# Graph attention by sorting: seeds kept as table rows, q's maximum taken through TensorE, one set of denominators, and a new order of every engine

### What does this kernel compute?

```python
def reference(x, adj, wq, wk, bm):      # x: (32, 512, 1024) f32, adj: (512, 512)
    h = jnp.maximum(_layernorm(x, axis=-1), 0.0)
    q = jnp.einsum('c,bcn->bn', wq, h)
    k = jnp.einsum('c,bcn->bn', wk, h)
    scores = q[:, None, :] + k[:, :, None]
    scores = jnp.where(scores > 0, scores, 0.01 * scores)
    att = jax.nn.softmax(scores, axis=-1)
    agg = jnp.einsum('bcn,bmn->bcm', h, att)
    out = jnp.einsum('oc,bcm->bom', adj, agg) + bm[None, :, None]
    return x + jax.nn.relu(out)
```

### What was edited?

- The seeds of both directions are copied by ScalarE into row 0 of the table buffer (`seed_rows`). The sorted rows are loaded at an offset of half a table row (`after`), so that the table of N + 1 rows is the buffer itself and sum i goes to row i + 1: 15 sums rather than 16, the last row of the table is written by a DMA of its own (`write_last_row`), and the separate first row goes away.
- The maximum of q is no longer a reduction over the row of 1024 elements: VectorE takes the maximum of 8 in each partition, TensorE spreads the 128 maxima into psC, and VectorE reduces those.
- `denominators` ran once for each four gathered tiles, and now runs once for all eight, in four separate steps.
- The order of the steps in a period is another on every engine.

```diff
-        tb = sb("tb", [P, NT, TW], f32)
+        tb_room = sb("tb", [P, NT * TW + RW], f32)
...
+        tb = tb_room[:, 0:NT * TW].rearrange("p (j c) -> p j c", j=NT)
+
+        after = tb_room[:, RW:RW + NT * TW].rearrange("p (j c) -> p j c", j=NT)
+        row0_halves = tb[:, 0, :].rearrange("p (s c) -> p s c", s=2)
 
...
+        SUMS = 2 * NT - 1
+
+        def after_done(b, j):
+            return b * SUMS + max(1, 2 * j)
 
         def before_done(b, j):
-            return b * 2 * NT + max(1, 2 * j)
-
-        def after_done(b, j):
-            return b * 2 * NT + min(2 * j + 3, 2 * NT)
-
...
             def write_table(b, i):
-                sp.wait_ge(s_ch, after_done(b, 2 * i + 1))
+                sp.wait_ge(s_ch, before_done(b, 2 * i))
                 sp.wait_ge(s_df, b + 1)
                 if b >= 2:
                     sp.wait_ge(s_gat[0], 64 * (b - 1))
                     sp.wait_ge(s_gat[1], 64 * (b - 1))
-                sp.dma_start(rows_of(tab[b % 2], 1)[:, 2 * i:2 * i + 2, :], tb[:, 2 * i:2 * i + 2, :])\
+                sp.dma_start(rows_of(tab[b % 2])[:, 2 * i:2 * i + 2, :], tb[:, 2 * i:2 * i + 2, :])\
                   .then_inc(s_tabw[i], 16)
 
-            def write_row0(b):
-                sp.wait_ge(s_r0, b + 1)
-                sp.wait_ge(s_Dr, b + 1)
-                sp.dma_start(tab[b % 2][0:1, RW:TW], row0[:, :]).then_inc(s_row0, 16)
+            def write_last_row(b):
+                sp.wait_ge(s_ch, before_done(b, NT - 1))
+                sp.wait_ge(s_df, b + 1)
+                if b >= 2:
+                    sp.wait_ge(s_gat[0], 64 * (b - 1))
+                    sp.wait_ge(s_gat[1], 64 * (b - 1))
+                sp.dma_start(tab[b % 2][N:N + 1, 0:RW], after[P - 1:P, NT - 1, RW:TW]).then_inc(s_last, 16)
 
             def load_sorted(b, i):
                 for t in range(NT):
                     sp.wait_ge(s_scat[t], 16 * (b + 1))
                 if b >= 1:
+
                     sp.wait_ge(s_tabw[i], 16 * b)
-                sp.dma_start(tb[:, 2 * i:2 * i + 2, RW:TW], rows_of(ysort, 0)[:, 2 * i:2 * i + 2, :])\
+                    if i < 3:
+                        sp.wait_ge(s_tabw[i + 1], 16 * b)
+                    else:
+                        sp.wait_ge(s_last, 16 * b)
+                sp.dma_start(after[:, 2 * i:2 * i + 2, RW:TW], rows_of(ysort)[:, 2 * i:2 * i + 2, :])\
                   .then_inc(s_rel[i], 16)
 
...
             for k in PERIODS:
+                if is_batch(k - 1):
+                    for i in range(1, 3):
+                        write_table(k - 1, i)
+                if is_batch(k - 2):
+                    store(k - 2, 0)
+                if is_batch(k - 1):
+                    write_table(k - 1, 3)
+                    write_last_row(k - 1)
+                if is_batch(k - 2):
+                    store(k - 2, 1)
+                if is_batch(k + 2):
+                    for i in range(2, 4):
+                        next_x(k + 2, i)
                 if is_batch(k):
                     for i in range(0, 4):
                         load_sorted(k, i)
                     for i in range(0, 2):
                         next_x(k + 3, i)
                 if is_batch(k):
+                    write_table(k, 0)
...
             def weight_columns(b):
                 pool.wait_ge(s_ws, 4 * b + 4)
                 pool.wait_ge(s_Dr, b + 1)
-                nc.gpsimd.tensor_tensor(tb[:, :, 0], wsums[:, 1, :], dcol[:, 0:1].broadcast_to([P, NT]), ALU.add)
-                nc.gpsimd.tensor_tensor(tb[:, :, RW], wsums[:, 0, :], dcol[:, 1:2].broadcast_to([P, NT]), ALU.add)\
-                  .then_inc(s_df, 1)
+                nc.gpsimd.tensor_tensor(after[:, :, RW], wsums[:, 1, :], dcol[:, 0:1].broadcast_to([P, NT]), ALU.add)
+                nc.gpsimd.tensor_tensor(tb[:, 1:NT, RW], wsums[:, 0, 0:NT - 1], dcol[:, 1:2].broadcast_to([P, NT - 1]),
+                                        ALU.add).then_inc(s_df, 1)
 
...
                 if t == 0:
                     for i in range(4):
                         pool.wait_ge(s_tabw[i], 16 * (b + 1))
-                    pool.wait_ge(s_row0, 16 * (b + 1))
+                    pool.wait_ge(s_last, 16 * (b + 1))
                     pool.wait_ge(s_ri, b + 1)
                     if b >= 1:
                         pool.wait_ge(s_T, GROUPS * b)
@@ -405,27 +428,25 @@
                   .then_inc(s_gat[t // 4], 16)
 
             for k in PERIODS:
-                if is_batch(k + 1):
-                    for i in range(0, 4):
+                if is_batch(k - 1):
+                    gather(k - 1, 7)
+                if is_batch(k + 2):
+                    inverse_root(k + 2)
+                if is_batch(k):
+                    weight_prefix(k)
+                    weight_columns(k)
+                if is_batch(k + 1):
+                    for i in range(0, 6):
                         scatter(k + 1, i)
                 if is_batch(k):
-                    for i in range(0, 4):
+                    for i in range(0, 5):
                         gather(k, i)
                 if is_batch(k + 1):
-                    scatter(k + 1, 4)
-                if is_batch(k):
-                    gather(k, 4)
-                if is_batch(k + 1):
-                    for i in range(5, 8):
+                    for i in range(6, 8):
                         scatter(k + 1, i)
                 if is_batch(k):
-                    for i in range(5, 8):
+                    for i in range(5, 7):
                         gather(k, i)
-                if is_batch(k + 3):
-                    inverse_root(k + 3)
-                if is_batch(k + 1):
-                    weight_prefix(k + 1)
-                    weight_columns(k + 1)
 
...
-            def first_row(b):
+            def seed_rows(b):
                 act.wait_ge(s_C, NT * (b + 1))
                 if b >= 1:
-                    act.wait_ge(s_row0, 16 * b)
-                nc.scalar.activation(row0[:, 1:O + 1], psC[0:1, 1, :], ACT.Copy).then_inc(s_r0, 1)
+                    act.wait_ge(s_tabw[0], 16 * b)
+                nc.scalar.activation(row0_halves[:, :, 1:O + 1], psC[:, :, :], ACT.Copy).then_inc(s_seed, 1)
 
             def weight_seeds_out(b):
                 act.wait_ge(s_D, b + 1)
                 if b >= 1:
                     act.wait_ge(s_df, b)
-                    act.wait_ge(s_row0, 16 * b)
+                    act.wait_ge(s_tabw[0], 16 * b)
                 nc.scalar.activation(dcol[:, :], psT[:, 0, 0:2], ACT.Copy)
-                nc.scalar.activation(row0[:, 0:1], psT[0:1, 0, 1:2], ACT.Copy).then_inc(s_Dr, 1)
+                nc.scalar.activation(row0_halves[:, :, 0], psT[:, 0, 0:2], ACT.Copy).then_inc(s_Dr, 1)
 
...
-                act.wait_ge(s_den, 2 * b + t // 4 + 1)
+                act.wait_ge(s_den, b + 1)
...
-            def q_and_k(b):
+            def k_columns(b):
+                dve.wait_ge(s_ev, NT * (b + 1))
+                nc.vector.tensor_scalar(kcol[:, b % 2, :], yst[:, :, U2C], qk_scale[:, 1:2], None, ALU.mult)\
+                  .then_inc(s_kc, 1)
+
+            def q_maxima(b):
+                dve.wait_ge(s_ev, NT * (b + 1))
+                if b >= 1:
+                    dve.wait_ge(s_qx, b)
+                nc.vector.reduce_max(colmax[:, :], yst[:, :, QC], AX.X).then_inc(s_cm, 1)
+
+            def q_maximum(b):
+                dve.wait_ge(s_qx, b + 1)
+                if b >= 1:
+                    dve.wait_ge(s_nb, b)
+                nc.vector.reduce_max(qmax[:, :], psC[:, 0, 0:P], AX.X).then_inc(s_qm, 1)
+
+            def minus_maximum(b):
+                dve.wait_ge(s_qm, b + 1)
+                nc.vector.tensor_scalar(nb[:, b % 2, :], mq_scale[:, :], qmax[:, :], None, ALU.mult).then_inc(s_nb, 1)
+
+            def z_columns(b):
                 i = b % 2
-                dve.wait_ge(s_ev, NT * (b + 1))
-                nc.vector.tensor_scalar(kcol[:, i, :], yst[:, :, U2C], qk_scale[:, 1:2], None, ALU.mult)\
-                  .then_inc(s_kc, 1)
-                dve.wait_ge(s_qrow, 2 * b + 2)
-                nc.vector.reduce_max(qmax[:, :], qrow[:, :], AX.X).then_inc(s_qm, 1)
-                dve.wait_ge(s_qm, b + 1)
-                nc.vector.tensor_scalar(nb[:, i, :], mq_scale[:, :], qmax[:, :], None, ALU.mult).then_inc(s_nb, 1)
+                dve.wait_ge(s_kc, b + 1)
                 dve.wait_ge(s_nb, b + 1)
                 nc.vector.tensor_scalar(zcol[:, i, :], kcol[:, i, :], nb[:, i, 0:1], Z_CAP / (1.0 - SLOPE),
                                         ALU.subtract, ALU.min).then_inc(s_z, 1)
...
-            def denominators(b, h):
-                at = slice(4 * h, 4 * h + 4)
-                n = 2 * (2 * b + h)
-                r = rcol[:, b % 4, at]
-                dve.wait_ge(s_gat[h], 64 * (b + 1))
+            def scaled_weights(b):
+                for h in range(2):
+                    dve.wait_ge(s_gat[h], 64 * (b + 1))
                 dve.wait_ge(s_r, b + 1)
```

(315 more changed lines are left out.)

203 lines of the change are left out of this document (37 added, 166 removed).

### What does the profiler show before the change?

One profiled execution on the slowest core, in us unless ns is written; L12 is line 12 of the kernel. 1 busy time (PEld: TensorE's weight loads), 2 busy tenths in 40 slices (PEclk: granted clock), 3 DMA queues, 4 the chain that ended last, 5 costly groups with the idle time before them and its releaser, 6 DMA issues.

```text
span 1765.1 us, 27537 instructions
## 1 busy us (share of the span) xinstructions
PE 1438.6 (82%) x8592; PEld 1008.2 (57%) x8592; DVE 1467.9 (83%) x2747; ACT 1350.2 (76%) x2341; POOL 798.7 (45%) x1015
## 2 busy tenths in 40 slices
PE   4888889888878888888988788888878988888843
PEld 3555666655566555566656566655556656556522
DVE  5769888889878889898888888888978888988764
ACT  3678777878877778787788778877877878887753
POOL 2344444554435554344545344555434555444341
PEclk9999899998889998899999889989888989888965
DMA  6267888998888988898998889998878998987776
GB/s 250 97 242 287 315 322 295 354 337 308 319 312 303 347 316 316 313 348 299 327 357 312 324 305 362 322 317 322 324 294 308 344 322 315 332 323 304 267 285 269
DMA packets 150117, 543.48 MB, mean 308 GB/s; under 512 B 18098, under 2 KB 18098, under 8 KB 133588
## 3 DMA queue, kind: packets, MB, share of 16 engines
q1 hardware_dynamic: 90756, 338.27, 50.9%
q0 software_dynamic: 57344, 202.93, 32.5%
q10 hardware_dynamic: 1872, 0.53, 0.2%
HBM read 271.59 MB, written 270.08 MB: 307 GB/s over the span
## 4 chain that ended last, share of the span: by engine, by line
PE 27%; POOL 20%; issue 19%; DMA 17%; DVE 10%; ACT 5%; POOLq 0%; SPq 0%; ACTq 0%; DVEq 0%
PE psY L959 16%; DMA gat<-tab,ri 11%; POOL gat L403 11%; POOL ysort L392 8%; PE psC L977 7%; PE psT L999 4%; DVE junk_d L685 2%; DMA tb<-ysort 2%; DMA ysort<-yst,rank 2%; ACT junk_a L491 2%; DVE qmax L672 1%; ACT yst L527 1%; DVE tb L753 1%; DVE x_sb L737 1%; DVE tb L764 1%
## 5 line engine op out<-in xcount | busy, mean ns | idle before, releaser
L959 PE MATMUL psY<-w_sb,h_sb 128*128 128x257 f16 x6144 | 744.7, 284 | 90.7 <-ACT yst L527 86.6
L959 PEld LDWEIGHTS psY<-w_sb,h_sb 128*128 128x128 f16 x6144 | 619.1, 102 | 222.8 <-ACT yst L527 95.6
L977 PE MATMUL psC<-yst,mask 128*128 128x512 f32 x1024 | 492.4, 637 | 12.4 <-ACT mask L514 12.4
L392 POOL DMA_INDIRECT ysort<-yst,rank x256 | 292.9, 1144 | 398.2 <-DVE rank L703 334.9
L977 PEld LDWEIGHTS psC<-yst,mask 128*128 128x128 f32 x1024 | 207.9, 209 | 255.5 <-issue 244.2
L403 POOL DMA_INDIRECT gat<-tab,ri x256 | 276.7, 1081 | 118.1 <-issue 71.2
L999 PE MATMUL psT<-ident,gat 128*128 128x128 f32 x1024 | 190.0, 330 | 171.0 <-DVE x_sb L737 143.0
L685 DVE SCALAR_TENSOR_TENSOR junk_d<-qrow,yst,tie 128x1024 int8<-128x1024 f32 x256 | 318.6, 1282 | 0.0
L491 ACT ACTIVATE junk_a<-qrow,kcol,qk_scale 128x1024 int8<-128x1024 f32 x256 | 314.0, 1228 | 0.0
L519 ACT ACTIVATE gat<-gat,bco 128x512 f32<-128x512 f32 x256 | 173.0, 715 | 160.7 <-DVE bco L723 160.5
L999 PEld LDWEIGHTS psT<-ident,gat 128*128 128x128 f32 x1024 | 140.3, 168 | 221.9 <-issue 190.8
(11 more groups left out here) (87 smaller groups left out, 992.4 us busy)
## 6 DMA issues: line engine op xcount, KB each, us to landing
tab<-tb SPq DMA_DIRECT2D x128, 1032.0 KB, 7.6
tb<-ysort SPq DMA_DIRECT2D x128, 516.0 KB, 8.2
x_sb<-in_x_dram SPq DMA_DIRECT2D x128, 512.0 KB, 5.1
out_dram<-x_sb SPq DMA_DIRECT2D x128, 512.0 KB, 8.7
ysort<-yst,rank POOLq DMA_INDIRECT x256, 5.2
gat<-tab,ri POOLq DMA_INDIRECT x256, 6.0
gat<-in_adj_dram SPq DMA_DIRECT2D x4, 256.0 KB, 9.3
tab<-row SPq DMA_DIRECT2D x32, 2.0 KB
```

What stands on the lines that cost most here:

```text
L392: nc.gpsimd.indirect_dma_start(ysort, bass.IndirectOffsetOnAxis(ap=rank[:, t:t + 1], axis=0), yst[:, t, :], None).then_inc(s_scat[t], 16)
L959: step = nc.tensor.matmul(psY[:, t % 2, j, 0:WB], h_sb[:, hp, c, t * P:(t + 1) * P], w_sb[:, wp, c, j * WB:(j + 1) * WB], start=(c == 0 an ...
L977: step = nc.tensor.matmul(psC[:, i, :], mask[:, t % MB, i, :], yst[:, t, 1:O + 1], start=(t == 0), stop=(t == NT - 1))
```

### How long did it take before?

| | |
|---|---|
| median of 3 runs | 1783.05 us (1774.84 to 1789.48) |
| profiled execution, time | 1767.02 us |
| its span | 1765.1 us |
| TensorE, VectorE, ScalarE, GpSimd busy | 82%, 83%, 76%, 45% |
| mean granted clock of TensorE | 0.893 of full |
| DMA | 543.48 MB, mean 308 GB/s |

### What happened to the run time?

Run time went up by 2.3%.

The changed kernel took 1825.55 us (median of 4 runs, 1810.91 to 1831.65) against 1782.45 us for the kernel before on the same chip: a ratio of 1.0231, 95% interval 1.0155 to 1.0306. It is slower by 2.3%, outside the range that was given. The profiled spans are 1809.2 and 1765.1 us.

What follows compares the result with a forecast made beforehand. VectorE was taken to pace a ring through the buffer of gathered rows; minus 2.3, plus 6.0, minus 3.7 us is nearly zero, yet 0.7 us a period, 22 us in all, was taken as kept: 1760 us, range 1710 to 1815.

Steps and rivals of the forecast that it cites:

- a ring: Closed chain through the one buffer of gathered rows, paced by VectorE; 53.93 us a period, about 31 periods.
- with slack: TensorE may wait 2 us while ScalarE scales five tiles ahead of the fourth output tile, without cost.
- VectorE's saved work: Smaller maximum, one sum and four denominator steps fewer on VectorE: 2.2 us a batch, 68 us in all, mostly lost.
- four combinations behind the wait: Four combinations and one residual add move from inside the wait for gathered rows to behind it: 3.5 us.
- the gather's gain: First gather issue to denominators shrinks from 21.8 to about 19.5 us, with two scatters rather than four between issues.
- waits that should have gone: From the denominators to the last transpose, perhaps 1.5 us of waits go.
- moved work: Combinations, residual add and ranks 4 and 5 moved between denominators and last transpose: plus 6.0 us.
- two rank steps of VectorE: Ranks 4 and 5 now stand ahead of the add that lets the last transpose go: 2.5 us.
- The ring's sum: Change of one period: minus 2.3, plus 6.0, minus 3.7 us, nearly zero.
- taken as kept: Part of VectorE's saved work that shortens the run: 0.7 us a period, 22 us in all.
- The way to the other side that was named: Last table rows, written behind a store awaiting two adds, land 1.5 us after the last transpose: about 1815 us.

### Why was the prediction wrong?

The forecast was 1760 us, 22 us less than before; the changed kernel took 1825.55 us against 1782.45. Both forecast and measurement go by a ring, one turn a batch: the last transpose frees the one buffer of gathered rows, the next gather fills it, the denominators start when all rows have landed, then come the combinations, the ranks of a later batch, and again the last transpose.

**Main cause.** The change makes the denominators once, behind the last of the eight gathered tiles. So the four combinations of VectorE and the four scaled tiles of ScalarE that used to be done while the gather went on come behind it, in the ring that paces the kernel. That part alone, put into the kernel before, made it 4.5% slower (ratio 1.0451): denominators to last combination grew from 13.96 to 16.82 us, and the period from 52.43 to 54.86. In the changed kernel the same is seen once a second limit is out of the way: with the weight-seed products behind the last output tile, one set of denominators gave a ratio of 1.0333 and two sets 0.9858, side by side on one chip (1.0333 / 0.9858 = 1.048), and 54.26 against 51.38 us a period. The rest of the change gives back about 2%: 1.0231 / 1.0451 = 0.979, measured on different occasions, so this is rough.

**Not separated: VectorE's combinations or ScalarE's scaled tiles.** With this part alone in the kernel before, the way over VectorE (last combination) grew by 2.86 us, and the way over ScalarE's evictions to TensorE's output tile 7, which q and so the first rank need, by 3.05 us (13.31 to 16.36). The profile's chain goes over the second there, which the forecast did not have in its sum, and over VectorE's sums and combinations in the changed kernel.

**A second limit of almost the same length.** In the changed kernel two sets of denominators alone gained nothing (ratio 1.0339). The change set the small weight-seed products of TensorE ahead of output tiles 6 and 7; before, they stood between the two. With the two sets TensorE came early to them, waited 139.8 us in all for GpSimd's sums over the sorted rows, and then, in one period, ran output tiles 6 and 7 in 8.1 us at a granted clock of 0.65; VectorE waited 133.0 us for the last tile. In the changed kernel the two ways end together: the last combination 14.98 us behind the denominators, output tile 7 14.9 us behind them. So neither undoing is worth anything alone (ratios 1.0339 and 1.0333), and both together are worth 4.6% against the second alone. The forecast let TensorE wait at the evictions "with slack". There was little: ScalarE's copy of tile 7 ended 0.9 us on average ahead of the step of VectorE that reads it, and 0.03 us ahead in 6 of 26 periods.

**Right: VectorE's saved work, and that it would not count as such.** The forecast was 2.2 us less work a batch; VectorE's busy time fell by (1467.9 - 1393.8) / 32 = 2.3 us. That the idle time grows in its place is what happened, and by more than the saved work: from 1765.1 - 1467.9 = 297 us to 1809.2 - 1393.8 = 415 us.

**Right in kind: four combinations behind the wait.** The forecast counted them with one add, 3.5 us; the kernel before with this part alone, and without the add, shows 2.9 us. So this cost, the largest of them, was in the forecast; what failed are the terms that were to balance it.

**First term that failed: the gather's gain.** From the first gather to the denominators the forecast took 2.3 us off, for two scatters fewer between the issues (its 21.8 us were read from one turn). It was 22.65 to 20.88, 1.8 us; with the pause ahead of the first gather (0.82 to 0.99) 1.6 us are left. The ten issues from the first to the eighth gather took longer apiece: GpSimd's gathers were busy 1233 ns on average rather than 1081. Why was not tried.

**Second term that failed: waits that should have gone.** For the stretch from the denominators to the last transpose the forecast was plus 6.0 us for moved work, minus 2.2 for saved work, minus 1.5 for waits, 2.3 us in all; it was 32.09 - 28.96 = 3.1 us. With work moved and saved as forecast, that leaves 0.7 us for the waits, not 1.5. A new wait stands against them: the residual adds wait 105.3 us in all for ReLU rather than 18.9.

**Right number, wrong reason.** The forecast put 2.5 us on two rank steps of VectorE set ahead of the adds that release the last transpose. From first rank to last transpose the time did grow, 2.4 us. But the add waited for ScalarE's ReLU, which waited for transpose 5, and TensorE makes that one behind two seed tiles (5.4 us), then a third seed tile (1.7 us) ahead of the last two. The two rank steps stand in time in which the add waits anyway. Putting the old order around the last transposes back on all engines cut this stretch to 10.77 us, and the kernel was slower (ratio 1.0402), since four scatters came between the gathers again and first to eighth gather took 16.48 us for 13.78 (15.15 with that order in the kernel before).

**Third term that failed: the one that set the sign.** The ring's sum came to nearly zero, and then 0.7 us a period was taken as kept, without a row behind it. With the two sizes above the sum is minus 1.6 plus 3.1, 1.5 us more a period; 1.5 us x 31 is 47 us, and the measured difference of the medians is 43 us. The three misses, 0.7 us at the gather, 0.8 us at the waits and 0.7 us taken as kept, are the 2.2 us a period between the forecast and the measurement.

**The way to the other side that was named** (the table's last rows landing behind the last transpose) did not occur: in one turn of the changed kernel the last of the four writes of the table landed at 969.7 us, the last transpose ended at 970.4, and the first gather started at 971.2. It was close there; in the 26 periods that landing came 1.0 to 10.0 us ahead of the first gather. The landing of the single last row, which has a write of its own, is not in the trace. ScalarE's five scaled tiles in a row did stop TensorE (128.7 us in all, 86.6 before), but evicting output tile 3 ahead of them made the kernel slower still (ratio 1.0447). In its trace TensorE came earlier to the weight-seed products and waited there for the weight sums.

### What carries over to other kernels?

A step that waits for a whole batch of transfers instead of half saves small instructions and moves all that could have been done in the wait behind it: price it by the stretch from the last landing to the release of the buffer, not by the instructions that go. When undoing a suspect gains nothing, look for the wait that took its place and undo both: here one undoing gave 1.0339, the other 1.0333, both 0.9858. In an engine that works in order, a tiny step that waits for a long chain belongs behind the large work that needs nothing of it: with two sets of denominators that move took the ratio from 1.0339 to 0.9858.

### What did the runs show of the hardware?

A pause of TensorE can cost more than itself. With the two sets of denominators alone, output tile 5 (24 products) took 2.85 us at a granted clock of 1.00; after 3.9 us without a product, two tiles took 8.11 us at 0.65, where twice 2.85 is 5.7. In the changed kernel the same happens behind a wait of 4.45 us for the eviction: 24 products take 5.34 us at 0.50, which is 1.2 GHz. Not every pause does it: with the two sets and the weight-seed products behind tile 7, TensorE stood 2.0 us and then ran three tiles in 8.21 us at a granted clock of 1.00.

```profile
943.00 5.34 PE L995 MATMUL psY<-w_sb,h_sb 128*128 128x257 f16 x24 [4.45 <-ACT yst L549]
```

```profile
942.90:948.10 5.20, 5.10 (x24) 0.50 0.61 208
948.10:954.20 6.10, 6.10 (x56) 0.96 0.23 77
```

The Trainium skill ("TensorE: Matmul & The Clock Gate", "HAM oscillation — how this bites in real kernels") describes a kernel in which the wait between stretches of products puts the engine back to half rate each time; the pauses of 3.9 and 4.45 us agree.

A tiny step of GpSimd can take 5 us and more beside VectorE. The add of 128x8 elements that makes the weight column took 207 ns at the least and 6105 ns at the most in the changed kernel (median 766), and the one at 949 us ran while VectorE's sums and combinations followed each other without a gap:

```profile
949.24 5.08 POOL L405 TENSOR_TENSOR tb<-wsums,dcol 128x8 f32<-128x8 f32 x1 [3.00 <-ACT tb L528]
954.28 0.21 POOL L406 TENSOR_TENSOR tb<-wsums,dcol 128x7 f32<-128x7 f32 x1
```

The Trainium skill ("SBUF — State Buffer", "SBUF: two separate sides") says that the two engines share one pair of ports, that an operation of VectorE with two inputs from SBUF can hold it against one of GpSimd that reads SBUF, and that the loser blocks. It gives the block as the length of the other's instruction; here the step outlasted seven of VectorE's operations and ended at the first gap in VectorE's run, at 954.27 us. So it was with all 14 of the 32 that took over 4.7 us: each ended at the first gap, which was 0.10 us long. But 17 others took 0.3 to 0.8 us while VectorE ran without a gap, so a full run of VectorE is not enough to block the step. No run here separates the two engines to show the cause. It seems to have cost nothing in that turn, since the last table rows were issued at 959.5 us and the gather began at 971.2 us.
